# Ternary feed-forward weights made in the attention's units, and the scale diagonal built two blocks later

### Which function is being tuned?

```python
def _rmsnorm(x, g):
    return g * (x * jax.lax.rsqrt(jnp.mean(x * x, axis=-1, keepdims=True) + EPS))

def _act_quant(x):
    scale = 127.0 / jnp.clip(jnp.max(jnp.abs(x), axis=-1, keepdims=True), 0.0001, None)
    y = jnp.clip(jnp.round(x * scale), -128, 127) / scale
    return x + jax.lax.stop_gradient(y - x)

def _ternary_quant(w):
    s = jnp.mean(jnp.abs(w))                       # over the whole matrix
    wq = jnp.round(jnp.tanh(w / (s + EPS))) * jnp.arctanh(s)
    return w + jax.lax.stop_gradient(wq - w)

def _linear_bit(x, w, g):
    return jnp.einsum('bsd,od->bso', _act_quant(_rmsnorm(x, g)), _ternary_quant(w))

x = x + _L0_xattn_ref(_layernorm(x), ctx_2048, ...)     # 16 heads of 32, 256 context rows a sequence
x = x + _L0_attn_ref(_layernorm(x), ...)                # Mamba: 1024 channels, 16 states
# feed-forward: w1, w2 are 2048 x 512, w3 is 512 x 2048
h = silu(_linear_bit(x, w1, g1)) * _linear_bit(x, w2, g2)
x = x + _linear_bit(h, w3, g3)
```

### What does the change do?

The block `ffn_weights` is gone. The weights come in 24 chunks of 128 x 1024. In attention units 1 to 6 four chunks a unit are loaded and their absolute values summed on VectorE; in units 7 and 8, now outside the loops, the sums are spread by a matmul into psM and the means and logarithms made; in units 9 to 14 the chunks are loaded again, tanh is taken on ScalarE, VectorE rounds them to bfloat16, and they are stored in DRAM. The ternary w1 and w2 are loaded over Mamba's input weights in the last group, w3 at the start of the feed-forward part, and g1 to g3 in the last group, into an area that held `log1p` and `uT[0]`. The norm's factors of units 0 to 13 are made in the last Mamba group, those of 14 and 15 in the first feed-forward units. Within an attention unit the instruction that builds `sdiag` moves from block 0, ahead of the evacuation, to block 2.

```diff
@@ -112,7 +112,7 @@
         cols = sb("cols", [P, 2 * DC])
         bqs = sb("bqs", [P, DC])
         swq = sb("swq", [P, DC])
-        bvB, bpB, swpB = sb("bvB", [P, D]), sb("bpB", [P, D]), sb("swpB", [P, D])
+        bvB, bpB, swpB = (f["gains"][:, WCHUNK + n * D:WCHUNK + (n + 1) * D] for n in range(3))
...
@@ -143,6 +143,11 @@
         oint = sb("oint", [P, D], BF16)
         ointT = sb("ointT", [P, DC, P], BF16)
         proj = xn
+        raw = [wint[0][:].rearrange("p c k -> p (c k)").bitcast(F32), wint[1][:].rearrange("p c k -> p (c k)").bitcast(F32),
+               w["diag"][:].rearrange("p k t -> p (k t)")]
+        tern = [f["gains"][:, b * WCHUNK // 2:(b + 1) * WCHUNK // 2].bitcast(BF16) for b in range(2)]
+        asum, wsum, winv3 = sb("ffn_asum", [P, 3 * WN]), sb("ffn_wsum", [P, 3]), sb("ffn_winv", [P, 3])
+        wmean, lns = sb("ffn_wmean", [P, 3]), sb("ffn_lns", [P, 2, 3])
...
@@ -203,9 +216,32 @@
                 sp.wait_ge(kv_done, (u - 1) * BLK)
                 sp.dma_start(ctx_raw[p], io["ctxT"][bass.ds(u, 1)].rearrange("a p c t -> (a p) c t")).then_inc(ctx_in[p], 16)
 
-            with sp.Fori(1, U // 2) as i:
+            def load_raw(v, n, sweep):
+
+                b = n % 3
+                sp.wait_ge(raw_used, PER * (v - 1 - 2 * sweep) + max(n - 2, 0) + 1)
+                sp.sem_inc(sp_turns, 1)
+                sp.dma_start(raw[b], io["wffn"][bass.ds(PER * (v - 1 - SECOND * sweep) + n, 1)].rearrange("a p k -> (a p) k")).then_inc(raw_in[b], 16)
+
+            def store_tern(v, n):
+                sp.wait_ge(raw_used, PER * (v - 3) + n + 2)
+                sp.sem_inc(sp_turns, 1)
+                sp.dma_start(f["dram"][bass.ds(PER * (v - 1 - SECOND) + n, 1)].rearrange("a p k -> (a p) k"), tern[n % 2]).then_inc(f["stored"][n % 2], 16)
+
+            with sp.Fori(1, 4) as i:
                 for p in range(2):
                     load(2 * i + p, p)
+                    for n in range(PER):
+                        load_raw(2 * i + p - 1, n, 0)
+            for p in range(2):
+                load(8 + p, p)
+            with sp.Fori(5, U // 2) as i:
+                for p in range(2):
+                    load(2 * i + p, p)
+                    for n in range(PER):
+                        load_raw(2 * i + p - 1, n, 1)
+                    for n in range(PER):
+                        store_tern(2 * i + p - 1, n)
             sp.wait_ge(kv_done, U * BLK)
             load_win(sp, io, w)
 
...
@@ -326,11 +365,13 @@
                 link(dve.tensor_scalar(row[:], row[:], ROUND + 127.0, ROUND - 127.0, ALU.min, ALU.max))
                 return dve.tensor_scalar(out[:], row[:], ROUND, None, ALU.subtract)
 
-            def prepare(u, first=False):
+            def prepare(u):
 
                 link(dve.tensor_scalar(xn[:], xres[:, bass.ds(u, 1), :].rearrange("p a d -> p (a d)"),
                                        mv[:, bass.ds(u, 1), 0], rstd[:, bass.ds(u, 1)], ALU.subtract, ALU.mult))
                 quantise(xn, xmax, sx, isx, xint).then_inc(xint_made, 1)
+
+            def scale_diagonal(u, first=False):
                 if not first:
                     dve.wait_ge(sx_spread, u)
                 dve.tensor_scalar(sdiag[:], c["ident"][:], sx[:, 0:1], None, ALU.mult).then_inc(sdiag_made, 1)
@@ -387,7 +428,37 @@
                 dve.sem_inc(dve_turns, 1)
                 dve.bn_stats(statsout[:, bass.ds(u, 1), :].rearrange("p a d -> p (a d)"), xu)
 
-            def unit(u, before=True, after=True):
+            def absolute_sum(u, n):
+
+                dve.wait_ge(raw_in[n % 3], 16 * (2 * (u - 1) + n // 3 + 1) if n % 3 == 0 else 16 * u)
+                dve.sem_inc(dve_turns, 1)
...
+                dve.tensor_reduce(asum[:, bass.ds(PER * (u - 1) + n, 1)], raw[n % 3], AX.X, ALU.add,
+                                  apply_absolute_value=True).then_inc(raw_used, 1)
+
+            def integers(u, n):
+
+                dve.wait_ge(tanh_made, PER * (u - 1 - SECOND) + n + 1)
+                dve.wait_ge(f["stored"][n % 2], 16 * (2 * (u - 1 - SECOND) + n // 2) + 1)
+                dve.tensor_scalar(tern[n % 2], raw[n % 3], ROUND, ROUND, ALU.add, ALU.subtract).then_inc(raw_used, 1)
+
+            def weight_means(i):
+
+                if i == 0:
+                    dve.wait_ge(wsum_spread, 1)
+                    dve.tensor_scalar(wmean[:], psM[:, 0:3], 1.0 / (F * D), None, ALU.mult).then_inc(wmean_made, 1)
+                    dve.wait_ge(wmean_made, 1)
+                    link(dve.tensor_scalar(winv3[:], wmean[:], EPS_W, None, ALU.add))
+                    dve.reciprocal(winv3[:], winv3[:]).then_inc(winv_made, 1)
+                if i == 6:
+                    dve.wait_ge(ln_made, 2)
+                    link(dve.tensor_tensor(lns[:, 0, :], lns[:, 0, :], lns[:, 1, :], ALU.subtract))
+                    link(dve.tensor_scalar(lns[:, 0, :], lns[:, 0, :], 0.5, None, ALU.mult))
+                    m, k = lns[:, 0, :], f["coef"]
+                    dve.tensor_scalar(k[:, 0:1], m[:, 0:1], 0.5, None, ALU.mult)
+                    dve.tensor_copy(k[:, 2:3], m[:, 2:3])
+                    link(dve.tensor_scalar(k[:, 1:2], m[:, 0:1], m[:, 1:2], 0.5, ALU.mult, ALU.mult))
+
+            def unit(u, before=True, after=True, sweep=None):
                 for i in range(BLK):
                     if i < BLK - 1:
                         maxima(u, i + 1)
...
@@ -399,28 +470,47 @@
                         evacuate(u - 1, 1)
                     if i == 1 and before:
                         normalise(u - 1)
+                    if i == 2 and after:
+                        scale_diagonal(u + 1)
                     if i == 4:
                         evacuate(u, 0)
                     if i == 5 and after:
                         queries(u + 1)
                     if i == 7 and before:
                         residual(u - 1)
+                    if sweep == 0 and i in ASLOT:
+                        absolute_sum(u, ASLOT.index(i))
+                    if sweep == 1 and i in TSLOT2:
+                        integers(u, TSLOT2.index(i))
+                    if type(u) is int and u == 7 and i == 2:
+                        dve.wait_ge(raw_used, 3 * WN + 1)
+                        dve.tensor_reduce(wsum[:], asum[:].rearrange("p (j n) -> p j n", j=3), AX.X, ALU.add).then_inc(wsum_made, 1)
+                    if type(u) is int and u == 8:
+                        weight_means(i)
                     if not after and i in (2, 4, 6):
                         if i > 2:
                             dve.wait_ge(w["powers_made"], i // 2 - 1)
                         mamba_norm(dve, link, w, statsout, range(0, KNOWN), i // 2 - 1)
 
-            prepare(0, True)
+            prepare(0)
+            scale_diagonal(0, True)
             queries(0, True)
             statistics(range(4, U))
             maxima(0, 0)
             unit(0, before=False)
             dve.wait_ge(rstd_made, 2)
-            with dve.Fori(0, U // 2 - 1) as i:
+            with dve.Fori(0, 3) as i:
                 ch.enter(i, 2 * 17)
                 for p in range(2):
-                    unit(2 * i + 1 + p)
-            ch.leave(U // 2 - 1)
+                    unit(2 * i + 1 + p, sweep=0)
+            ch.leave(3)
+            unit(7)
+            unit(8)
+            with dve.Fori(4, U // 2 - 1) as i:
+                ch.enter(i - 4, 2 * 17)
+                for p in range(2):
+                    unit(2 * i + 1 + p, sweep=1)
+            ch.leave(3)
             unit(U - 1, after=False)
             evacuate(U - 1, 1)
             normalise(U - 1)
...
@@ -480,7 +570,20 @@
                     act.wait_ge(o_done, n - 1)
                 act.copy(probT[:, i % 2].rearrange("p k t -> p (k t)"), psT[:]).then_inc(probT_made, 1)
 
-            def unit(u, p, before=True, after=True):
+            def tanh_weights(u, j, n):
+
+                v = u - 1 - SECOND + 6
+                act.wait_ge(raw_in[n % 3], 16 * (2 * v + n // 3 + 1) if n % 3 == 0 else 16 * (v + 1))
+                act.sem_inc(act_turns, 1)
+                act.activation(raw[n % 3], raw[n % 3], ACT.Tanh, scale=winv3[:, bass.ds(j, 1)]).then_inc(tanh_made, 1)
+
+            def logarithms():
+                act.wait_ge(wmean_made, 1)
+                act.activation(lns[:, 0, :], wmean[:], ACT.Ln, bias=1.0).then_inc(ln_made, 1)
+                act.activation(lns[:, 1, :], wmean[:], ACT.Ln, bias=1.0, scale=-1.0).then_inc(ln_made, 1)
+                act.wait_ge(winv_made, 1)
+
+            def unit(u, p, before=True, after=True, j=None):
                 for i in range(BLK):
                     if i < BLK - 1:
                         exps(u, i + 1)
...
@@ -495,6 +598,10 @@
                         ointT_out(u - 1)
                     if i == 3 and after:
                         sx_out(u + 1)
+                    if j is not None and i + 1 in TSLOT2:
+                        tanh_weights(u, j, TSLOT2.index(i + 1))
```

(155 more changed lines are left out.)

97 lines of the change are left out of this document (3 added, 94 removed).

### What did one profiled run look like?

One profiled execution on the slowest core, in us unless ns is written; L12 is line 12 of the kernel. 1 busy time (PEld: TensorE's weight loads), 2 busy tenths in 40 slices (PEclk: granted clock), 3 DMA queues, 4 the chain that ended last, 5 costly groups with the idle time before them and its releaser, 6 DMA issues. The chain is left out here.

```text
span 2131.2 us, 27443 instructions
## 1 busy us (share of the span) xinstructions
PE 1842.4 (86%) x8873; PEld 1431.7 (67%) x8910; DVE 1591.8 (75%) x2044; ACT 1218.1 (57%) x2569; POOL 1136.1 (53%) x601
## 2 busy tenths in 40 slices
PE   5899899999989977798989899898999988449998
PEld 4788788888878855576766667666676766225554
DVE  5545644545555454899999999999998999588886
ACT  2333333333333455777685857668585765378886
POOL 3212211121221021989798978979887899125443
PEclk9899999999999988899999999999999999779999
DMA  7010000000000012011020201102020130400000
GB/s 271 1 34 26 20 20 20 20 20 27 32 20 20 0 79 83 0 43 40 4 79 1 84 1 43 40 4 81 0 82 1 34 128 1 156 32 21 16 21 25
DMA packets 27435, 86.74 MB, mean 41 GB/s; under 512 B 4408, under 2 KB 5696, under 8 KB 23616
## 3 DMA queue, kind: packets, MB, share of 16 engines
q1 hardware_dynamic: 27328, 85.45, 11.2%
HBM read 80.98 MB, written 4.46 MB: 40 GB/s over the span
## 5 line engine op out<-in xcount | busy, mean ns | idle before, releaser
L947 POOL TENSOR_TENSOR hs<-duT,bc 128x1024 f32<-128x1024 f32 x256 | 597.6, 2359 | 34.5 <-PE psY L1304 32.7
L1304 PE MATMUL psY<-hs,half_ident 128*128 128x256 f32 x2048 | 512.5, 404 | 97.2 <-DVE hs L1045 96.9
L1304 PEld LDWEIGHTS psY<-hs,half_ident 128*128 128x128 f32 x2048 | 409.5, 202 | 188.5 <-DVE hs L1045 119.3
L1138 ACT ACTIVATE psA<-dtT,decay 128x252 f32<-128x252 f32 x1024 | 423.4, 459 | 0.2
L1037 DVE TENSOR_TENSOR_SCAN psA<-psA,hs 128x1024 f32<-128x1024 f32 x160 | 365.9, 2287 | 16.8 <-ACT psA L1138 13.4
L355 DVE TENSOR_REDUCE nmax<-psS 128x2 f32<-128x512 f32 x128 | 88.3, 691 | 275.6 <-PE psS L604 275.2
L472 ACT ACTIVATE prob<-psS,nmax 128x256 f32<-128x256 f32 x256 | 107.2, 470 | 312.3 <-DVE nmax L355 312.3
L964 POOL TENSOR_TENSOR hs<-hs,bc 128x1024 f32<-128x1024 f32 x96 | 226.2, 2356 | 84.0 <-DVE hs L1037 84.0
L242 POOL COPY qblk<-qT 32x512 f32<-32x512 f32 x64 | 38.8, 606 | 398.4 <-DVE qT L348 396.4
L1037 DVE TENSOR_TENSOR_SCAN hs<-psA,hs 128x1024 f32<-128x1024 f32 x96 | 218.8, 2279 | 6.0 <-ACT psA L1138 6.0
L1326 PE MATMUL psP<-xnT,winT 128*128 128x256 f32 x928 | 215.9, 386 | 5.6 <-DVE zs L1007 2.4
(11 more groups left out here) (232 smaller groups left out, 3176.2 us busy)
## 6 DMA issues: line engine op xcount, KB each, us to landing
bc<-ssm_rows SPq DMA_DIRECT2D x64, 512.0 KB, 4.0
ctx_raw<-in_ctxT SPq DMA_DIRECT2D x16, 1024.0 KB, 4.8
w_raw<-in_w SPq DMA_DIRECT2D x2, 4096.0 KB, 18.5
xres<-in_x SPq DMA_DIRECT2D x4, 1024.0 KB, 15.2
winT<-in_win SPq DMA_DIRECT2D x1, 4096.0 KB, 12.4
winT<-in_w SPq DMA_DIRECT2D x1, 4096.0 KB, 15.9
out_x<-out_row SPq DMA_DIRECT2D x16, 256.0 KB, 2.0
wkv_raw<-in_wkvT SPq DMA_DIRECT2D x2, 1024.0 KB, 10.8
```

Of the source, the lines that this page charges most:

```text
L947: pool.tensor_tensor(hs[:, s % RING], duT[:, s // 4, :].unsqueeze(1).to_broadcast([P, NQ, TG]), bc[:, 0, q * NQ:(q + 1) * NQ, :], ALU.mult ...
L1138: ins = act.activation(psA[:, s % 2, n, :, 1:L], d, ACT.Exp, scale=decay[:, k, m:m + 1])
L1304: ins = pe.matmul(psY[:, k % 2, 0:TG], half[:], hs[:, s % RING, n, :], start=False, stop=(SUMMED.index(s) % 4 == 3 and n == NQ - 1))
```

### How long did it take before?

| | value |
|---|---|
| median of 3 runs | 2129.16 us |
| profiled execution | 2133.01 us, span 2131.2 us |
| TensorE busy over the span | 1842.4 us (86%) |
| VectorE / ScalarE / GpSimd busy | 1591.8 / 1218.1 / 1136.1 us |
| attention, 100 to 600 us: TensorE / VectorE / ScalarE / GpSimd busy | 465.24 / 263.61 / 179.25 / 97.77 us of 500 |
| Mamba, 722 to 1750 us: the same four | 896.58 / 904.70 / 695.81 / 803.88 us of 1028 |
| end of the last Mamba group, 1750 to 1800 us: VectorE / GpSimd busy | 49.60 / 50.00 us of 50 |
| weights, 1832 to 1870 us: TensorE / VectorE / ScalarE busy | 9.71 / 23.63 / 20.07 us of 38, granted clock 0.67 |
| weights, 1870 to 1886 us: the same three | 1.01 / 13.03 / 12.60 us of 16, granted clock 0.50 |
| feed-forward units, 1886 to 2132 us: the same three | 217.72 / 198.59 / 198.64 us of 246, granted clock 0.96 |
| attention, 300 to 600 us: mean of `sdiag` (128 x 128) on VectorE, 7 instructions | 3967 ns |
| same stretch: mean of the absolute maximum over 512 elements | 686 ns |

### What did the forecast say?

Bounds: the stage between Mamba and feed-forward, where nothing overlaps, and TensorE in the attention, waiting for the evacuation. Sum: 2129 - 42 - 40 + 4 + 4 + 4 + 2 - 1 = 2060 us, range 2040 to 2084, 8 times in 10.

### Faster or slower?

Run time went up by 0.54%.

The changed kernel took 2139.35 us (median of six runs, 2134.73 to 2143.18) against 2127.36 us for the kernel before in its six runs. The ratio is 1.0054, with a 95% interval of 1.0031 to 1.0077: slower by half a per cent. The prediction was 2060 us, with 2040 to 2084 as its range.

What follows compares the result with a forecast made beforehand.

Steps and rivals of the forecast that it cites:

- delays that the new weight work would bring into the attention's units: Attention units: added sums, tanh and roundings delay single blocks by 4 us; VectorE and ScalarE about half and a third busy.
- The last Mamba group: Last Mamba group, GpSimd and VectorE saturated: two powers of 2.90 us and the norm's small instructions add 4 us.
- The removed stage: Between Mamba and the feed-forward part: the 42.7 us stage goes, about 1 us stays, 42 us off.
- The first feed-forward units: Feed-forward start: the rest of the norm's work adds 2 us; TensorE starting without the half-speed clock takes 1 us off.
- The scale diagonal: Attention, 13 units: `sdiag` moved to block 2, behind GpSimd's split, ends the 3.1 us evacuation wait, 40 us off.
- The other way that the prediction named: Attention units 1 to 14: loads, sums and stores hold TensorE 1 us in each of 112 blocks, 2145 us; slower 0.03.

### Why was the prediction wrong?

**The main cause: five attention units stood still behind a queue.** The prediction forecast 2060 us, and the changed kernel took 2139.35 us. It gave 4 us to delays that the new weight work would bring into the attention's units. It looked at whether VectorE and ScalarE had room for it. They had: units 1 to 6, with their absolute sums, take 42.0 to 42.7 us, with TensorE never idle. What it did not follow was the order of SyncE's issues, which it put at nothing. SyncE carries out its waits in order, and the load of the context that GpSimd must split at the start of a unit was put behind that same unit's four stores, which wait for roundings late in the unit. GpSimd then spread the next queries late, and TensorE waited 11.4 to 13.1 us, five times, 61.1 us in all, with about 2.6 us more at the lower clock behind the wait that was read closely. From unit to unit it was 55.6 to 57.4 us there. With the context load put ahead of chunks and stores, and nothing else changed, three of these five steps took 42.4 to 42.6 us and two 45.5 and 48.5 us, and the kernel fell from 1.0054 to 0.9771 of the time before. The change had placed the load one unit later than it is needed: the context that unit u splits is that of unit u + 2. The attention was forecast 32 us shorter and became 18.7 us longer; this is 51 us of the 79 us by which the forecast missed, and with the load ahead the attention was 33.7 us shorter than before. Most of the rest is the last Mamba group, 20 us, and Mamba's other groups, 7 us.

**The lower clock.** TensorE's granted clock was 1.00 in the stretches of units with no gap and 0.88 in the one with the 12.6 us gap, and the first matmuls behind the gap took 2.07 and 2.27 us where later ones of the same kind took 1.08 and 1.29 us: its 1.2 GHz level against 2.4 GHz. The Trainium skill, "TensorE: Matmul & The Clock Gate", section "What's actually happening", says that the clock gate follows how busy the engine has been and that an idle TensorE drops to 1.2 GHz; these rows agree.

**The last Mamba group: the term was mis-sized.** The prediction added 4 us for two powers on GpSimd and some small instructions. It became 24.2 us. The powers' own length was about right (2.59 us each, where the prediction took 2.90). But GpSimd runs several of the group's slots ahead of VectorE, and each power was set in the same slot on both engines. So GpSimd had to wait until VectorE had come to that slot, 10.9 and 6.1 us, and had lost its lead when it went on; VectorE then waited for GpSimd in turn, 10.1 us, and TensorE 27.8 us. With the powers placed later on GpSimd the group took 170.9 us instead of 188.2 us (164.0 before), and the kernel went from 1.0054 to 0.9983.

**Both together.** With the two repairs the kernel took 2067.73 us, 0.970 of the time before. It holds all the weight work inside the attention's units, so the idea that this work fits beside TensorE was right; its waits were set in the wrong places. That the time is close to the forecast of 2060 us is partly luck. Its attention was 37.8 us shorter (forecast 32), its last group 10.9 us longer (forecast 4), and Mamba's other groups 7.3 us longer, of which the forecast had nothing.

**The removed stage: right.** Forecast 42 us, measured 42.4 us from the end of Mamba's block to the first normalised input. The first feed-forward units paid 2.0 us, forecast 2 us less 1.

**The scale diagonal: right in size by itself, wrong in why and in where it counts.** The prediction said that VectorE's 128 x 128 diagonal of scales takes 4.6 us only because GpSimd's split of the context runs beside it, and that building it later takes away 40 us of waiting for the evacuation that stands behind it. Moved alone in the kernel before it brought 1.7%, some 36 us, but six waits of about 3 us were left, since the rounding ahead of the evacuation was then caught for 4.68 us instead. The trace of before showed this already: in 4 of the 13 units with the wait it was the rounding that was caught. So the waits fell only from 40.5 to 17.8 us. What brought the gain near the forecast is the clock, which the prediction put at nothing: a wait of 3.1 us costs a unit 3.4 to 6.2 us, by how far the clock falls behind it. Two errors nearly cancelled, which is luck. In the changed kernel the late context load had moved the split to another block, and there the diagonal's place made no difference (1.0067 against 1.0054 with it put back). With the context load first again it was worth 1.8%.

The Trainium skill, "SBUF — State Buffer", section "Who interferes with whom", says that VectorE and GpSimd share one pair of ports, that one of them blocks fully for the other's whole instruction, and that a `tensor_scalar` can be such an instruction while a `tensor_reduce` is not. The traces agree: the diagonal took 0.28 us beside an idle GpSimd and 4.59 us beside its 4.63 us split. A running maximum (`tensor_reduce`) that started inside a split, at 180.11 us in the changed kernel, took its usual 0.69 us.

**The other way that the prediction named.** It gave a slower kernel a chance of 0.03, by new loads, sums and stores that hold TensorE up 1 us in every block, at 2145 us. Its own terms give another time, 2129 - 42 - 40 + 112 = 2159 us before the small ones, and its mechanism did not occur: the units of the first sweep were held up nowhere. That the measured time lay near 2145 us is luck too.

**Mamba's other groups: not settled.** They took 7.0 us more in the changed kernel's profile, though their code is the same but for where two tiles lie. A group behind the first takes between 123.3 and 126.8 us in the profiles of all kernels here. Often the granted clock goes with it, 0.97 in those of 123.3 us and 0.93 in most of 126.3 us, but one of 126.8 us had 0.97 as well. In the kernel with the diagonal moved alone, whose Mamba code is exactly that of before, the first seven took 858.7 us against 848.4 us. So a difference of 7 us between two profiles is no sign of the change; what sets the length of these groups was not tested.

### What carries over to other kernels?

When loads and stores are added to an engine that issues DMAs in order, write down for each old load when it is issued now, and behind which waits; room on the computing engines says nothing about it. When two engines work with one ahead of the other, a handshake between them belongs behind the lead: where both meet it at the same point of the program, the leader loses its lead. When one instruction is caught behind another engine, look in every unit which one is caught, since moving it can let its neighbour be caught instead. And before crediting an edit with a gain, ask whether another part of the same change has already removed what it was to remove.

### What was not expected of the hardware?

With the two powers of the last Mamba group placed later on GpSimd, VectorE's instructions on 14 elements, which take 0.16 and 0.17 us beside an idle GpSimd, took 2.27 and 2.26 us beside GpSimd's instructions of 2.3 us: how long such an instruction was held went by GpSimd's length and not by its own size. One of the two is a `tensor_tensor` with both inputs in SBUF, the other a `tensor_scalar`.

The same gap can cost the clock or not. In the kernel before, TensorE waited 3.1 us in each of 13 units. Behind the wait at 405 us its matmuls ran at full clock, and the step to the next unit's statistics was 45.4 us; behind the one at 357 us they took nearly twice as long, and the step was 48.2 us, where units with no wait take 42.0 us. Less the wait itself, that puts the clock's loss at 0.3 to 3.1 us. Behind the five gaps of 11.4 to 13.1 us it was 1.5 to 3 us by the same estimate, against units of 42.4 us: no more than behind the short ones.
